# Recommendation model: nine tables looked up by one-hot products instead of six or seven, products packed 27 wide and stored by half tile

### Which function is being tuned?

```python
# ids (2048, 26); tbl_t (vocab_t, 128), 7 tables of 1000 rows, 11 of 1250, 7 of 12500, one of 125000
e = jnp.stack([tbl_0[ids[:, 0]], ..., tbl_25[ids[:, 25]]], axis=1)         # (2048, 26, 128)
combined = jnp.concatenate([r_dense_output[:, None, :], e], axis=1)        # (2048, 27, 128)
inter = jnp.einsum('bfd,bgd->bfg', combined, combined)
flat = inter[:, iu, ju]                                                    # triu, k=1: 351 pairs
h = jnp.concatenate([r_dense_output, flat, r_dense_output], axis=1)        # (2048, 607)
h = jnp.maximum(h @ W_top1 + b_top1, 0.0)                                  # 512
h = jnp.maximum(h @ W_top2 + b_top2, 0.0)                                  # 256
y = h @ W_top3                                                             # (2048, 1)
```

### What was edited?

- Nine tables, seven of 1000 rows and two of 1250, are looked up by one-hot products in every chunk (42 steps, 8 or 10 for a table); GpSimd gathers the other 17. The features are reordered so that gathered ones come first.
- The ids reach all partitions as int32 by a broadcasting DMA for each pair of tables, instead of by a product and a copy. The one-hot buffers are 3 instead of 4, the lookups have two PSUM banks instead of one.
- Four samples are packed 27 wide (108 rows). A bank (108 x 416) is evicted whole, even banks by ScalarE and odd ones by VectorE.
- The diagonal blocks are stored after each half tile, four DMAs each; pairs are read back in runs of 16 samples (64 bytes), at the start of the next chunk.
- The transposes of the next tile stand between the products of the present one. Parts of the MLP of the chunk before the last move into the last chunk.
- All nine tables are staged at the start in buffers that are free then, among them the second gather buffer.

```diff
+ROWS_STEP = 125
+OH_BUFS = 3
+IDS_BUFS = 2
+HOT_AHEAD = 2
+HOT = (5, 10, 12, 13, 16, 17, 20, 1, 2)
+def feature_order(sparse):
+    return [0] + [t + 1 for t in range(sparse) if t not in HOT] + [t + 1 for t in HOT]
...
+    half = sparse // 2
+    short = (half, 1, sparse - half)
+    long = [(d - 1, sparse + 1, sparse) for d in range(1, half + 1)]
+    lines, at = [], 0
+    for cell, step, n in long[:FOUR] + [short] + long[FOUR:]:
...
-    hot_of = [hot[:len(hot) - ODD_ONLY], hot]
-    gathered = [[t for t in range(len(tables)) if t not in hot_of[par]] for par in range(2)]
...
+    gathered = [t for t in range(len(tables)) if t not in HOT]
...
+    groups = [(n, min(FOUR, NG + 1 - n)) for n in range(0, NG + 1, FOUR)]
...
+    units, n = [], 0
+    while n < len(HOT):
+        most = 2 if n + 1 < len(HOT) and vocab[n] == vocab[n + 1] else 1
+        units.append(list(range(n, n + most)))
+        n += most
...
+    CKS = [v // ROWS_STEP for v in vocab]
...
+    HALF = GBANKS // 2
...
+    period = [("gram", 0), ("turn", 0), ("gram", 1), ("gram", 2), ("turn", 1), ("gram", 3), ("gram", 4), ("turn", 2),
+              ("gram", 5), ("turn", 3), ("gram", 6), ("gram", 7), ("turn", 4)]
+    assert NGRP == 5 and GBANKS == 8
+    places = [(tl, place) for tl in range(TILES) for place in period]
+    last_places = [(0, place) for place in period] + [(1, ("gram", kb)) for kb in range(GBANKS)]
+    HOT_PLACES = len(places) - 2
+    SPLIT_AT = 9
...
+    def hot_at(at, ahead=0):
+        first = STEPS * min(at, HOT_PLACES) // HOT_PLACES
+        past = STEPS * min(at + 1, HOT_PLACES) // HOT_PLACES
+        return range(min(first + ahead, STEPS) if at else 0, min(past + ahead, STEPS))
...
+    EARLY = (M1 - 1) * len(slices)
+    def early_at(at):
+        n = at - LAST_SPLIT_AT - 1
+        of = len(period) - LAST_SPLIT_AT - 1
+        return mlp_products[n * EARLY // of:(n + 1) * EARLY // of] if 0 <= n < of else []
...
+        hot_ids = sb("hot_ids", [P, IDS_BUFS, PAIRED, CHUNK], I32)
...
+        gram = sb("gram", [P, 2, GCOLS, RUN], F32)
...
+        spare = [(turned[:, 1, :, :].rearrange("p b f -> p (b f)"), CHUNK * F),
+                 (rows[:, 1, :, :].rearrange("p n d -> p (n d)"), NG * D),
+                 (gram[:].rearrange("p e c i -> p (e c i)"), 2 * GCOLS * RUN)]
...
+        ps_hot = [psum(f"ps_hot{n}", [P, PAIRED, CHUNK]) for n in range(2)]
...
-        last_reads = ([r for n, r in enumerate(reads) if n % 3 != 2], reads[2::3])
-        def store_gram(c, par):
-            to = scratch[c].rearrange("j (f g) i -> (j f) g i", g=WIDE)
-            nc.sync.dma_start(to[:, 0:FM, :], gram[:, par, :, :]).then_inc(gram_stored, 16)
-            nc.sync.dma_start(to[:, FM:WIDE, :], gram[:, par, 0:WIDE - FM, :]).then_inc(again_stored, 16)
-        def read_pairs(eng, c, read, done):
-            cell, step, n, k, row = read
-            src = scratch[c][:, cell:cell + (n - 1) * step + 1:step, :].rearrange("j g i -> g j i")
-            dst = pairs[row:row + n, k, :].rearrange("r (j i) -> r j i", j=4)
...
+        def read_line(eng, c, line, done):
+            cell, step, n, k, row = line
+            src = in_scratch(c).rearrange("h j x i -> x (h j) i")[cell:cell + (n - 1) * step + 1:step]
+            eng.dma_start(pairs[row:row + n, k, :].rearrange("r (m i) -> r m i", i=RUN), src).then_inc(done, 16)
...
+            def load_unit(c, par, u):
+                _, e = unit_no(c, par, u)
+                if u >= IDS_BUFS:
+                    sp.wait_ge(hot_ready, STEPS * c + FIRST[u - IDS_BUFS + 1])
+                elif not is_first(c):
+                    sp.wait_ge(hot_ready, STEPS * (c - 1) + FIRST[UNITS + u - IDS_BUFS + 1])
+                unit = [HOT[n] for n in units[u]]
+                step = unit[1] - unit[0] if len(unit) > 1 else 1
+                src = ids_t[unit[0]:unit[-1] + 1:step, bass.ds(c * CHUNK, CHUNK)]
+                sp.dma_start(hot_ids[:, e, 0:len(unit), :], src.partition_broadcast(P)).then_inc(ids_up[e], 16)
+            def store_half(c, tl, e):
+                sp.wait_ge(gram_out_a, HALF // 2 * (2 * (TILES * c + tl) + e + 1) + 1)
+                sp.wait_ge(gram_out_v, HALF // 2 * (2 * (TILES * c + tl) + e + 1) + 1)
+                for j in range(FOUR):
+                    to = in_scratch(c)[2 * tl + e, j].rearrange("(f g) i -> f (g i)", g=FM)
+                    of = gram[j * F:(j + 1) * F, e, j * FM:(j + 1) * FM, :].rearrange("f g i -> f (g i)")
+                    sp.dma_start(to, of).then_inc(gram_stored[e], 16)
+            def read_pairs(c, which, last=False):
+                for e in range(2):
+                    sp.wait_ge(gram_stored[e], 16 * FOUR * TILES * (c + 1))
+                if not is_first(c):
+                    sp.wait_ge(x_ready, c)
+                for line in which:
+                    read_line(nc.sync, c, line, last_up[0][line[3]] if last else pairs_up)
...
+            def chunk_step(c, par, tiles_left):
+                t = TILES * c
+                nxt = (c + 1, 1 - par)
+                if tiles_left:
+                    load_unit(*nxt, 1)
+                if not is_first(c):
+                    read_pairs(c - 1, lines)
+                else:
...
+                if tiles_left:
+                    load_unit(*nxt, 2)
+                store_half(c, 0, 0)
+                sp.wait_ge(turn_ready, turns(t + 1, 0))
+                if tiles_left > 1:
...
+                if tiles_left:
+                    load_unit(*nxt, 3)
+                store_half(c, 0, 1)
...
+                store_half(c, 1, 0)
+                if tiles_left > 2:
+                    sp.wait_ge(turn_ready, turns(t + 2, 0))
+                    load_dense(t + 4, 0)
+                    load_unit(c + 2, par, 0)
+                store_half(c, 1, 1)
...
+            def load_table(n):
+                src = tables[HOT[n]].rearrange("(p c) d -> p (c d)", c=CKS[n])
+                sp.dma_start(stage[n][0:112], src[0:112]).then_inc(stage_up[n], 16)
...
+                    pool.wait_ge(turn_ready, NGRP * (2 * TILES * p + tt + 1))
+                    if tt == 1:
+                        pool.wait_ge(lo_ready, len(HOT))
                     pool.sem_inc(tiles_begun, 1)
-                    for n, t in enumerate(gathered[tt // TILES]):
+                    for n, t in enumerate(gathered):
                         pool.indirect_dma_start(
                             rows[:, tt % 2, n, :], None, tables[t],
                             bass.IndirectOffsetOnAxis(ap=idx[:, tt, t:t + 1], axis=0)).then_inc(
...
+            def hot_step(c, par, s, tables_new=False):
+                u, step = steps[s]
+                g, e = unit_no(c, par, u)
                 if step == 0:
                     if tables_new:
...
+                        pe.wait_ge(lo_ready, units[u][-1] + 1)
+                    pe.wait_ge(look_out, g + 1)
+                pe.wait_ge(hot_ready, STEPS * c + s + 1)
+                for i, n in enumerate(units[u]):
                     for part, tab in enumerate((tab_hi, tab_lo)):
...
+                        last = nc.tensor.matmul(ps_hot[e][:, i, :], tab[0:ROWS_STEP, BASE[n] + step, :],
+                                                onehot[0:ROWS_STEP, (STEPS * par + s) % OH_BUFS, i, :],
+                                                start=(step == 0 and part == 0 and i == 0),
+                                                stop=(step == unit_steps[u] - 1 and part == 1), skip_group_check=True)
                 last.then_inc(hot_used, 1)
...
+            def gram_bank(c, par, tl, kb):
...
+                    pe.wait_ge(turn_out, NGRP * (TILES * c + tl + 1) + 2)
+                    pe.wait_ge(look_out, UNITS * (c + 1) + 2)
+                pe.wait_ge((gram_out_a, gram_out_v)[kb % 2], GBANKS // 2 * (TILES * c + tl) + kb // 2 + 1)
+                for i in range(FOUR):
+                    at = tl * P + FOUR * (FOUR * kb + i)
+                    four = turned[:, par, at:at + FOUR, :]
+                    last = nc.tensor.matmul(ps_gram[kb % 2][0:GROWS, i * GCOLS:(i + 1) * GCOLS],
                                             four.rearrange("d b f -> d (b f)"), four[:, :, 1:F],
                                             start=True, stop=True)
                 last.then_inc(gram_ready, 1)
...
+            def next_tile(c, par, nth, tl):
+                return (c, par, nth, 1) if tl == 0 else (c + 1, 1 - par, nth + par, 0)
+            def chunk_step(c, par, nth):
+                for at, (tl, (kind, n)) in enumerate(places):
+                    if kind == "gram":
+                        gram_bank(c, par, tl, n)
+                    else:
+                        turn_group(*next_tile(c, par, nth, tl), n)
+                    for s in hot_at(at):
+                        hot_step(c + 1, 1 - par, s)
+                    if not is_first(c):
+                        for product in mlp_at(at):
+                            mlp_product(c - 1, *product)
...
+            for u in range(UNITS):
```

(182 more changed lines are left out.)

507 lines of the change are left out of this document (181 added, 326 removed).

### What did one profiled run look like?

How to read it: one execution, slowest core, us unless ns; L and a number is a source line. 1 busy time by engine, 2 the same in 40 slices (tenths; PEclk the granted TensorE clock), 3 DMA queues, 4 the chain that set the end, 5 groups by cost and what they waited for, 6 DMA issues and landing times.

```text
span 451.8 us, 8765 instructions
## 1 busy us (share of the span) xinstructions
PE 377.4 (84%) x2782; PEld 349.9 (77%) x2782; DVE 223.7 (50%) x522; ACT 257.7 (57%) x528; POOL 316.2 (70%) x332
## 2 busy tenths in 40 slices
PE   0537889789998879997898799996998799667997
PEld 0537788678897879887887799896988799566976
DVE  5547685627335644565345725564345734244510
ACT  2235776628557665767457656766456655534542
POOL 4787777777777777777777777777777777774020
PEclk9997999959999999999899989999899989885899
DMA  3573232531225222431225222431234121521040
GB/s 121 158 190 108 74 102 61 173 82 48 60 54 186 70 52 63 162 90 49 59 68 177 61 53 52 167 87 46 59 119 129 52 58 52 177 71 41 9 135 2
DMA packets 32579, 40.42 MB, mean 89 GB/s; under 512 B 21377, under 2 KB 23958, under 8 KB 32532
## 3 DMA queue, kind: packets, MB, share of 16 engines
q0 software_dynamic: 10144, 20.59, 17.4%
q1 hardware_dynamic: 22414, 19.57, 13.6%
HBM read 30.15 MB, written 9.97 MB: 89 GB/s over the span
## 4 chain that ended last, share of the span: by engine, by line
POOL 68%; issue 22%; PE 7%; DMA 2%; ACT 1%; POOLq 0%; SPq 0%
POOL rows L504 68%; PE ps_gram L628 2%; PE ps_mlp L566 2%; PE ps_mlp L571 2%; DMA idx<-in_ids 1%; DMA rows<-in_tbl,idx 1%; PE ps_mlp L576 0%; PE ps_turn L566 0%; ACT h L712 0%; ACT h L707 0%; PE ps_turn L596 0%; POOLq L500 0%; SPq L453 0%; POOLq L496 0%; POOLq L502 0%
## 5 line engine op out<-in xcount | busy, mean ns | idle before, releaser
L504 POOL DMA_INDIRECT rows<-in_tbl,idx x312 | 309.9, 993 | 99.7 <-issue 99.7
L541 PE MATMUL ps_hot<-onehot,tab_hi 125*128 125x256 f32 x416 | 129.8, 333 | 34.0 <-DVE onehot L796 21.9
L628 PE MATMUL ps_gram<-turned 128*128 128x104 f32 x1024 | 142.2, 287 | 8.1 <-ACT turned L661 6.9
L695 ACT ACTIVATE gram<-ps_gram 32x104 f32<-32x104 f32 x256 | 88.1, 344 | 101.7 <-PE ps_gram L628 97.1
L628 PEld LDWEIGHTS ps_gram<-turned 128*128 128x128 f32 x1024 | 135.7, 205 | 13.0 <-issue 8.1
L796 DVE TENSOR_SCALAR onehot<-ids_all,row_no 125x512 fp32r<-125x512 f16 (+1 forms) x224 | 103.9, 482 | 76.8 <-PE ps_hot L541 71.0
L806 DVE COPY gram<-ps_gram 32x104 f32<-32x104 f32 x256 | 87.4, 342 | 96.4 <-PE ps_gram L628 91.2
L541 PEld LDWEIGHTS ps_hot<-onehot,tab_hi 125*128 125x128 f32 x416 | 83.2, 200 | 38.0 <-DVE tab_lo L862 20.1
L541 PE MATMUL ps_hot<-onehot,tab_lo 125*128 125x256 f32 x416 | 112.4, 291 | 0.0
L661 ACT ACTIVATE turned<-ps_turn 128x256 f32<-128x256 f32 (+2 forms) x105 | 84.9, 854 | 28.7 <-PE ps_turn L596 27.7
L541 PEld LDWEIGHTS ps_hot<-onehot,tab_lo 125*128 125x128 f32 x416 | 83.3, 200 | 0.0
(11 more groups left out here) (53 smaller groups left out, 162.7 us busy)
## 6 DMA issues: line engine op xcount, KB each, us to landing
gram_scratch<-gram SPq DMA_DIRECT2D x8, 832.0 KB
rows<-in_tbl,idx POOLq DMA_INDIRECT x312, 2.5
gram<-in_tbl SPq DMA_DIRECT2D x7, 500.0 KB
gram_scratch<-gram SPq DMA_DIRECT2D x8, 384.0 KB
pairs<-gram_scratch SPq DMA_DIRECT2D x92, 26.0 KB
dense_in<-in_r_dense_output SPq DMA_DIRECT2D x16, 64.0 KB
h<-in_W_top SPq DMA_DIRECT2D x2, 256.0 KB, 10.2
w<-in_W_top SPq DMA_DIRECT2D x1, 512.0 KB, 4.1
```

Source lines behind the costliest of these rows:

```text
L504: pool.indirect_dma_start(rows[:, tt % 2, n, :], None, tables[t], bass.IndirectOffsetOnAxis(ap=idx[:, tt, t:t + 1], axis=0)).then_inc(gath ...
L541: last = nc.tensor.matmul(ps_hot[:, n, :], tab[0:VP, u * PAIRED + n, step, :], onehot[0:VP, s % OH_BUFS, n, :], start=(step == 0 and part ...
L628: last = nc.tensor.matmul(ps_gram[kb % 2][:, i * 4 * FM:(i + 1) * 4 * FM], four.rearrange("d b f -> d (b f)"), four[:, :, 1:F], start=True ...
L695: last = nc.scalar.activation(gram_dst(par, tl, kb, j), gram_src(kb, j), ACT.Copy)
```

### What were the times without the change?

| | before |
|---|---|
| median of 3 | 454.23 us (452.43 to 454.47) |
| the profiled execution's span | 451.8 us |
| busy PE, PEld | 377.4 us (84%), 349.9 us (77%) |
| busy DVE, ACT, POOL | 223.7 us (50%), 257.7 us (57%), 316.2 us (70%) |
| busy PE in 230 to 280 us (one chunk) | 45.4 us of 50, granted clock 0.97 |
| chain that ended last | POOL 68%, issue 22%, PE 7%, DMA 2%, ACT 1% |
| DMA packets, bytes | 32,579, 40.42 MB; 21,377 under 512 B |

### What did the forecast say?

GpSimd bounded the kernel before; TensorE would bound it after. 44 us start, 38 for chunk 0, 291 for six chunks, 20 for the last and 25 tail make 418, with small stalls 420 us, range 402 to 442.

### Faster or slower?

Run time went up by 4.4%.

| | before | after |
|---|---|---|
| median of 4 | 453.69 us (452.43 to 454.47) | 474.52 us (470.69 to 476.45) |
| ratio after/before | | 1.0445 (1.0396 to 1.0493) |
| the profiled execution's span | 451.8 us | 472.4 us (its time 474.20) |
| busy PE, PEld | 377.4, 349.9 us | 390.8, 371.1 us |
| busy DVE, ACT, POOL | 223.7, 257.7, 316.2 us | 221.6, 229.2, 301.4 us |

The account below looks back on a forecast made before the run.

Parts of the forecast that it names:

- with small stalls, 420 us: Whole kernel: the terms add to 418 us, and small stalls bring the forecast to 420 us.
- rival: Pair reads, 5,616 runs of 64 bytes, late for the split: 7 us a chunk, 465 us; slower overall 0.09.
- what TensorE saved by no longer spreading the ids: TensorE, each chunk: dropping the products that spread ids, with fewer transposes, saves some 0.8 us.
- TensorE then needs about 48.5 us a chunk: TensorE after the change: it becomes the bound at 48.5 us a chunk, six chunks taking 291 us.
- 43 us of work before: TensorE before the change: of 45.4 us busy a chunk, 43 us taken as work without gaps.
- 48 more one-hot products: TensorE, each chunk: one-hot products go from 104 to 152, at 0.12 us each, adding 5.8 us.
- the sum: Whole kernel: 44 us start, 38 chunk 0, 291 six chunks, 20 last chunk, 25 tail, giving 418 us.
- The start: Kernel start: staging nine tables and 42 one-hot steps keep VectorE busy until about 44 us; chunk 0 adds 38.
- The end: Kernel end: 20 us for the last chunk plus 25 us for the tail.

### Why was the prediction wrong?

Forecast were 420 us (402 to 442) and faster with a chance of 0.87; measured were 474.52 us against 453.69, a ratio of 1.0445 (1.0396 to 1.0493).

**The main cause is ids that come late.** The change took the spreading of the ids over the partitions off TensorE and gave it to DMAs issued by SyncE, five a chunk of 256 samples (one for each unit, a pair of tables or a single one), into two buffers. In SyncE's program the load of unit 2 stands behind the 15 reads that bring back the products of the chunk before (the pairs), which take 9.2 us to issue, and the load of unit 1 behind the waits that end the chunk before. VectorE then waited 8.4 us in one chunk for ids (211 to 265 us), and TensorE 5.1 us for VectorE. With the same loads issued by ScalarE, right behind the work that shows a buffer to be free, a chunk fell from 53.3 to 48.6 us and the kernel to 451.69 us, ratio to before 0.9986 (0.9955 to 1.0018): 23 us, as much as the whole loss. With the ids fetched only once (so that other rows are looked up than asked for) and the start's gather freed of a wait as well, the kernel took 428.25 us, inside the range forecast. That the DMA engines were too full is ruled out as the main cause: their busy share rose from 0.44 to 0.48 when ScalarE issued the loads, and reading the pairs in four times longer runs (which brings other cells), with the ids left to SyncE, gave only 461.20 us and a chunk of 51.2. Nor is it that ScalarE's queue delivers faster: from there the ids of unit 2 took 6.6 us from request to use, from SyncE's 5.2, but they were asked for 8.7 us into the chunk instead of 16.1.

**The step that failed** is "with small stalls, 420 us": 2 us were given to the waits of the whole kernel. The prediction costed what each engine has to do and priced one wait only, as a rival, for the reads of the pairs. It wrote down what TensorE saved by no longer spreading the ids (0.8 us a chunk, with the fewer transposes) and never asked when the transfer that replaces this work would be issued. The diff had the answer, in the order of SyncE's chunk step.

**TensorE's pace came out right, in part by luck.** The forecast said "TensorE then needs about 48.5 us a chunk", from 43 us of work before and 48 more one-hot products at 0.12 us each (the two rows named for it are 0.20 us apart, being the first of a step behind other products; 0.12 is what follows, as in 217.08 to 217.20). Measured with the ids in time: 48.6 us. But TensorE was busy for only 45.6 of them (227.9 us in five chunks) and waited for 3.0, which the sum had at nearly nothing. What the sum had too large is in part the products of four samples, which it left as they were: before the change eight of them took 1.03 us and the next product began 0.81 us after their start, packed 27 wide they took 0.92 us and it began after 0.69 (214.34 to 215.03); with 16 such groups a chunk that is some 1.9 us, by my estimate. In the kernel after the change TensorE was the busiest engine, as said, but at 53.3 us a chunk it was waiting, and each stop for ids was followed by products at half rate: the same products took 238.6 us in five chunks and 227.9 with the ids in time, with clocks of 0.95 and 0.99.

**The start was mis-sized.** Forecast was the end of chunk 0 at 82 us (44 for staging the tables and the first one-hot steps, 38 for the chunk); it came at 103.4, against 82.7 before. That is 20.7 us lost, which the shorter last chunk and tail (13.8 us) partly paid for. Two waits lie side by side there. GpSimd stood for 24 us until 50.3 us, since the second gather buffer holds a staged table and the gather waited for all nine; and VectorE waited 14.6 us for ids in the first 106 us, those of unit 2 landing at 36.8 us, behind the tables. Freeing the gather alone left the end at 105.6 us, fetching the ids only once alone gave 96.6, both together 89.7 us and a kernel of 428.25 us. The wait of the gather stands in the diff too and was not in the sum. What holds the last 7.0 us, to 82.7, stays open; the larger tables and 42 instead of 24 one-hot steps are there, but were not tried apart.

**The rival was named for the wrong reason.** "The strongest way to a slower kernel is the read of the pairs", with four times as many runs of 64 bytes, late for the split of the pairs into a high and a low part, 7 us a chunk, 465 us. The size was near by luck, for two fifths of what was missing lay at the start, and the path was another: up to the last chunks the split did not wait for the pairs; the reads held up the ids that stand behind them in SyncE's program. With the ids issued elsewhere, longer runs left the chunk at 48.6 us. The Trainium skill ("DMA: Bandwidth & Descriptors", Issuing engines are not separate DMA queues) says that issuing from several engines only saves sequencer time, usually small beside the transfer. Here the traces show that time to be the point: 9.2 us to issue 15 reads, against the 5.2 us in which the ids behind them landed.

**The end was better than before, as forecast,** though longer than in the sum: from the end of chunk 6 to the end of the kernel 51.6 us, where it was 65.1 before and the sum had 45. The last chunk took 31.7 us instead of 20, the tail 19.9 instead of 25.

The sum against the trace: 21.4 us more at the start, 26.4 in six chunks (317.4 against 291), 6.6 at the end, together the 54.4 us between 418 and the span of 472.4.

### What carries over to other kernels?

When a change replaces work on an engine by a DMA, cost its issue slot: list the issuing engine's program in order, find what stands before it, and compare that with the time from the freeing of its buffer to its first use. A few transfers in a busy queue can cost more than the engine time they save; issuing them from an engine whose own work already comes after the buffer is free (here ScalarE) needed no extra wait and gave back as much as this change had lost. And where two waits lie side by side, taking away one can show nothing: the end of chunk 0, 103.4 us, went to 105.6 with the gather's wait gone, to 96.6 with the ids' gone and to 89.7 with both. Test them together before calling either harmless.

### What did the hardware show that was not expected?

- A read of the pairs of 26 KB took SyncE about 0.5 us from one issue to the next, whether it had many short runs or a quarter as many: 15 of them took 7.4 us in chunk 3 with 64-byte runs (ids fetched once) and 7.4 us with 256-byte runs (ids from ScalarE's queue). In the kernel after they took 9.2 us, one of them 1.6 us by itself; with 256-byte runs there, 7.9 us.
- After stops of TensorE of 2.9 and 2.3 us the next products ran at half rate (0.22 instead of 0.12 us apart, granted clock 0.50 in 223 to 225 and in 233 to 235 us), so 13.2 us less of idle came with 10.7 us less of busy time.
